# A hybrid convolution and attention network on one core: GpSimd's matrices for the next image in two parts, and another order of the steps

### What does this kernel compute?

```
x = x + bn(pointwise(gate * silu(bn(dwconv5x5(silu(bn(expand(x)))))))      # layer 0: 96 -> 576 channels -> 96;
                                                                           # kernels mixed per image from 4 experts by a router
x = x + local_attention(group_norm(x))      # layer 1: 7x7 window, cosine similarity, top 8, softmax, then an FFN
t = tokens(x)
t = t + fourier_mix(layer_norm(t))          # layer 2: 96 -> 192, FFT over 784 tokens, diagonal mix, inverse FFT, 192 -> 96
t = t + quantised_ffn(layer_norm(t))        #          96 -> 384 -> 96, values rounded to 8-bit floats
t = t + linear_attention(layer_norm(t))     # layer 3: 6 heads, no softmax
t = t + quantised_ffn(layer_norm(t))
```

### Which lines change?

GpSimd builds pairs 0 to 2 of the next image where it built all six, waits for VectorE's mixed projections (`wpw`), builds pairs 3 to 5, and in the next turn waits for the scaled projections (`wps`) before pairs 6 and 7. TensorE's second quantised contraction waits for two evictions of hidden banks at its start where it waited for three; each of its rows still waits for its own quantised activations. The first part of the inverse transform, the last expansion, the router and the convolution steps stand at other places in TensorE's program, and ScalarE empties its banks in the order that follows from it: group 5 of the convolution is emptied inside the softmax, and expansion 8 after the hidden layers of the second quantised part.

```diff
 # TensorE
                         def contract(l, p):
-                            pe.wait_ge(ready[f"ffn{l}_h16"], at[f"ffn{l}_h16"] + NQ)
+                            pe.wait_ge(ready[f"ffn{l}_h16"], at[f"ffn{l}_h16"] + NQ - l)
                             for n in range(NQ):
                                 pe.wait_ge(ready[f"ffn{l}_hq"], at[f"ffn{l}_hq"] + n + 1)
...
                         conv(10)
+                        rest(0)
                         excite(0)
-                        rest(0)
                         expand((4,))
...
-                        conv(17)
+                        conv(16)
...
-                        conv(26)
+                        conv(24)
...
-                        conv(38)
+                        conv(35)
...
-                        conv(40)
+                        conv(37)
...
-                                    conv(42)
+                                    conv(39)
...
                                 if t >= 2:
-                                    conv(42 + t)
+                                    conv(40 + t * 3 // 2 - 2)
...
-                        conv(53)
+                        conv(50)
                         rest(4)
+                        conv(60)
                         route(0)
-                        conv(61)
...
                                 if t == 1:
-                                    conv(62)
+                                    conv(64)
...
-                        conv(65)
+                        conv(67)
...
-                        conv(70)
+                        conv(71)
...
-                        conv(72)
+                        conv(73)
...
-                        conv(86)
+                        conv(85)
...
                         expand((0, 1))
                         inverse(1, range(NFT))
+                        inverse(0, (0,))
                         expand((2, 3))
                         rest(15)
-                        expand((8,))
+                        inverse(0, (1, 2))
                         rest(16)
                         rest(17)
-                        inverse(0, (0, 1))
+                        inverse(0, (3,))
                         rest(18)
-                        inverse(0, (2, 3))
+                        expand((8,))
                         rest(19)
 # ScalarE
                         rest(2)
+                        rest(3)
                         keep("C", (4,))
-                        rest(3)
                         if b:
                             act.wait_ge(ready["top_shifted"], at["top_shifted"] + 1)
                             A(e8[:], dif[:], ACT.Exp).then_inc(ready["top_exp"], 1)
+                        rest(4)
+                        if b:
                             act.wait_ge(ready["top_sum"], at["top_sum"] + 1)
                             A(l8[:], s8[:], ACT.Ln).then_inc(ready["top_log"], 1)
-                        rest(4)
-                        keep("C", (5,))
+                        if not b:
+                            keep("C", (5,))
                         if b:
                             act.wait_ge(ready["top_bias"], at["top_bias"] + 1)
                             for t in range(NT):
+                                if t == 4:
+                                    keep("C", (5,))
...
-                                    if (half_c, part) == (1, 1):
-                                        keep("C", (8,))
-                                if half_c == 0:
-                                    rest(12)
+                                    if part == 1:
+                                        if half_c == 0:
+                                            rest(12)
+                                        else:
+                                            keep("C", (8,))
...
                         rest(15)
-                        keep("E", (8,))
                         rest(16)
                         rest(17)
-                        rest(18)
                         if b:
                             act.wait_ge(ready["inverse"], at["inverse"] + 2)
                             A(odd_k[0], PB[0:C, 0, NEV:2 * NEV], ACT.Identity, scale=bnf[:, 0, 0:1]).then_inc(ready["odd_k"], 1)
+                        rest(18)
+                        keep("E", (8,))
                         silu_conv(range(NB - 1))
 # GpSimd, in matrices(ps, of_next)
                                     if p == 0:
                                         gp.wait_ge(ready["kerg"], at["kerg"] + 16 * RIN)
                                         if b:
                                             gp.wait_ge(ready["mixed"], at["mixed"] + 4)
+                                    if p == 3 and a:
+                                        gp.wait_ge(ready["wpw"], at["wpw"] + EXPERTS)
...
+                        if a and b:
+                            gp.wait_ge(ready["wps"], at["wps"] + 1)
                         matrices(range(WSLOTS, 8))
```

### What does the profiler show before the change?

How to read it: one execution, slowest core, us unless ns; L and a number is a source line. 1 busy time by engine, 2 the same in 40 slices (tenths; PEclk the granted TensorE clock), 3 DMA queues, 4 the chain that set the end, 5 groups by cost and what they waited for, 6 DMA issues and landing times. The chain is left out here.

```text
span 7024.4 us, 130226 instructions
## 1 busy us (share of the span) xinstructions
PE 6429.9 (92%) x47744; PEld 4431.2 (63%) x47744; DVE 4558.7 (65%) x14119; ACT 3638.2 (52%) x8525; POOL 2395.5 (34%) x2576
## 2 busy tenths in 40 slices
PE   5899999998999999899999989999999899999986
PEld 3666666666666666666666666666666666666664
DVE  1566666666666666576666666666666666676664
ACT  2455555555555555455555555555555555555553
POOL 3333333333333333333333333333333333333320
PEclk9999999999999999999999999999999999999996
DMA  4233233232332232332332323323323323323320
GB/s 95 53 65 69 54 72 69 55 72 56 65 74 56 64 75 57 63 74 52 69 71 53 71 58 64 74 56 65 73 56 65 74 58 63 74 58 63 73 45 6
DMA packets 775623, 443.87 MB, mean 63 GB/s; under 512 B 383985, under 2 KB 762115, under 8 KB 774946
## 3 DMA queue, kind: packets, MB, share of 16 engines
q1 hardware_dynamic: 774946, 435.15, 29.4%
HBM read 23.76 MB, written 19.27 MB: 6 GB/s over the span
## 5 line engine op out<-in xcount | busy, mean ns | idle before, releaser
L1477 POOL TENSOR_TENSOR wmat<-c_diag,kerg 128x320 f32<-128x320 f32 x2304 | 2045.9, 930 | 2422.2 <-issue 1260.8
L491 PE MATMUL PA<-hR,wmat 128*64 128x196 f32 x23040 | 2303.4, 345 | 128.2 <-PEq L1506 45.6
L491 PEld LDWEIGHTS PA<-hR,wmat 128*64 128x64 f32 x23040 | 1588.3, 141 | 805.5 <-issue 526.8
L869 ACT ACTIVATE accR<-PA 128x392 f32<-128x392 f32 x576 | 285.7, 496 | 764.9 <-PE PA L491 754.4
L553 PE MATMUL PB<-accC,wps 128*96 128x448 f32 (+3 forms) x1280 | 485.0, 521 | 1.2 <-DVE wps L1156 1.2
L1494 POOL TENSOR_TENSOR v<-enh,x 96x784 f32<-96x784 f32 x64 | 120.2, 1879 | 979.0 <-DVE enh L1373 979.0
L520 PE MATMUL PA<-xcur,c_exp_w 96*128 96x392 f32 x1024 | 420.2, 523 | 27.7 <-ACT h1p L879 20.6
L879 ACT ACTIVATE h1p<-PA,bn 128x392 f32<-128x392 f32 x512 | 338.5, 677 | 202.3 <-PE PA L520 192.6
L1205 DVE BATCH_NORM_STATS2 st<-PD 98x6 f32<-98x96 f32 x1536 | 271.2, 248 | 234.2 <-PE PD L560 234.2
L735 PE MATMUL PB<-big,vT 112*96 112x112 f32 (+1 forms) x2432 | 351.4, 287 | 68.1 <-ACT big L1051 68.1
L1335 DVE TENSOR_TENSOR big<-PC,c_mask 112x308 f32<-112x308 f32 (+2 forms) x448 | 200.5, 448 | 276.0 <-PE PC L698 268.6
(11 more groups left out here) (229 smaller groups left out, 11533.8 us busy)
## 6 DMA issues: line engine op xcount, KB each, us to landing
hR<-h1p SPq DMA_DIRECT2D x1024, 106.0 KB, 2.3
hR<-h1p SPq DMA_DIRECT2D x512, 212.0 KB, 4.9
accC<-accR SPq DMA_DIRECT2D x512, 196.0 KB, 3.5
hR<-h1x SPq DMA_DIRECT2D x512, 53.0 KB, 4.6
kerg<-kernp SPq DMA_DIRECT2D x512, 50.0 KB, 2.4
xcur<-in_x SPq DMA_DIRECT2D x64, 294.0 KB, 4.9
out_dram<-xw SPq DMA_DIRECT2D x64, 294.0 KB, 6.2
accC<-accR SPq DMA_DIRECT2D x128, 98.0 KB, 2.7
```

The lines of the kernel that those rows point to most:

```text
L491: ins = pe.matmul(PA[64 * t:64 * t + 64, bank("C", q), p % 2 * CW:(p % 2 + 1) * CW], wmat[:, p % WSLOTS, t, dx].rearrange("p c r -> p (c r ...
L869: A(accR[:, n % ASLOTS, :], src, ACT.Identity).then_inc(ready["kept"], 1)
L1477: m = gp.tensor_tensor(wmat[:, p % WSLOTS, t], cst["diag"][:].unsqueeze(1).unsqueeze(3).to_broadcast([128, K5, GC, ROUT]), taps.unsqueeze( ...
```

### How fast was the old version?

| | before |
|---|---|
| time, median of 3 runs | 7031.85 us (7021.62 to 7032.22) |
| profiled execution: its own time | 7026.16 us |
| profiled execution: span | 7024.4 us |
| TensorE matmul busy | 6429.9 us, 92% |
| VectorE busy | 4558.7 us, 65% |
| ScalarE busy | 3638.2 us, 52% |
| GpSimd busy | 2395.5 us, 34% |
| mean granted TensorE clock | 0.955 of full speed |

### What happened to the run time?

The kernel now needs 4.7% less time.

| | before | changed |
|---|---|---|
| time, median of 4 runs | 7026.74 us (7020.46 to 7032.22) | 6697.49 us (6692.1 to 6702.98) |
| ratio, 95% interval | | 0.9532 (0.9515 to 0.9548) |
| span of the profiled execution | 7024.4 us | 6697.9 us |
| TensorE matmul busy | 6429.9 us | 6343.4 us |
| span without a matmul (span less busy) | 594.5 us | 354.5 us |

The profiled spans differ by 326.5 us. Most of the second part goes with the granted clock, which has two levels, 1.2 and 2.4 GHz: a mean of 0.955 over 7024.4 us means some 630 us at the lower level, and 0.963 over 6697.9 us some 500.

The account below looks back on a forecast made before the run. TensorE, busy for 92% of the span, sets the time, and its waiting can be won: 2.4 plus 1.5 is 3.9 us times 62 images, some 240 us, so 6790 us, with 6700 to 6920 in 8 of 10 cases.

Parts of the forecast that it names:

- The image's end: Where TensorE's contraction waits for activations: splitting GpSimd's run frees VectorE, moved inverse and expansion steps fill the rest; 2.4 us per image.
- The selection: At the softmax: emptying the convolution bank inside it starts ScalarE's chain about 2 us earlier; 1.5 us per image.
- two further terms: Granted clock after stalls gives back about half a microsecond; redealt steps cost as much in new short waits; roughly cancel.
- the clock term: After TensorE's stalls the granted clock falls; fewer stalls should give back about half a microsecond.
- the two terms forecast: 2.4 us per image at the image's end and 1.5 in the selection, together 3.9 us per image.
- The slower way: Image's start: GpSimd's crowded pairs delay VectorE's output addition and sixth pair; TensorE waits 5 us per image, near 7100 us.

### Why the prediction missed its range

The kernel became 329 us faster (7026.74 to 6697.49 us), where some 240 us and a range down to 6700 us were forecast. The main cause: TensorE's waits at two places in each image are nearly gone. The waits for quantised activations at an image's end fell from 159.1 to 39.5 us, those in the selection from 111.8 to 1.6 us. Idle time as a whole fell by 240.0 us, and the same matmuls also run 86.5 us faster, most of it, by an estimate from the mean granted clock (0.955 before, 0.963 after), because that clock is at its lower level for less of the time.

**What bounds the kernel.** TensorE's waiting was named as what can be won, at an image's end and in the selection. That held for 240.0 of the 326.5 us between the profiled spans; the rest is faster matmuls. GpSimd's split (the next image's matrices built in two halves) and the selection's new order, put without the other changes into the old kernel, give 0.9533 of the old time, the whole change 0.9532.

**The image's end.** Foreseen was that VectorE's two additions would no longer be held by GpSimd's run of matrices. They take 1.04 us in place of 5.12. The Trainium skill, page SBUF — State Buffer, section Who interferes with whom, says that a VectorE instruction with two SBUF inputs contends with a GpSimd instruction that reads SBUF, and calls the port pair that they share an exclusive lock. The trace agrees: with the split taken out of the changed kernel the additions need 5.14 us again. The forecast gave 2.4 us per image, 149 us, to this and to the inverse and expansion steps moved ahead of the contraction. The split alone, put into the old kernel, gave 102 us (interval of its ratio 0.9809 to 0.9881). The moved inverse and expansion steps and the newly dealt convolution steps added nothing measurable: against the kernel with only the split and the selection's order, 59.5 us of idle time went, and 53.3 us came back as slower matmuls.

**A cost not foreseen.** Behind every twelve images, and more often at the program's two ends, lies a barrier, where every engine waits for all. The half of GpSimd's run that was put later now stands last there. TensorE's idle time at one barrier, in the kernel before:

```profile
1639.31 6.16 PE L491 MATMUL PA<-hR,wmat 128*64 128x196 f32 x40 [9.65 <-issue]
```

And in the changed kernel, with GpSimd's late half:

```profile
1554.18 5.20 POOL L1485 TENSOR_TENSOR wmat<-c_diag,kerg 128x320 f32<-128x320 f32 x6 [11.19 <-DVE wpw L1146]
...
1565.36 5.00 PE L491 MATMUL PA<-hR,wmat 128*64 128x196 f32 x40 [15.05 <-issue]
```

It is 5.4 us longer, about the late half's length. Over the program the waits behind barriers grew from 82.3 to 116.6 us, 34 us; in the changed kernel without the split they are 83.7 us.

**The selection.** The forecast was that ScalarE's chain starts about 2 us earlier, and that 1.5 us per image, 93 us, of TensorE's waits go with it. With the new order alone idle time did fall by about so much, 98.7 us. But that kernel was 208 us faster, since its matmuls took 98.6 us less.

**The step that failed** is the one that let two further terms cancel: "the granted clock falls after such stalls, which should give back about half a microsecond, and the redealt steps should cost as much". Over the whole change the matmuls took 86.5 us less, 1.4 us per image and not half of one, and no cost was left to set against it. New waits did come (34 us behind barriers, 13 for the second quantised part's input, 11 at the Fourier transform), but waits that no term named went in about the same amount (42 us at the expansion and at the linear attention's product, more in short ones). The direction of the clock term was right; its size was not read from a row. A row for a bound was at hand: a mean granted clock of 0.955 over 7024.4 us, with levels of 1.2 and 2.4 GHz, means some 630 us at the lower level, so up to some 315 us, 5 us per image, could be won there (an estimate).

That idle time fell by 240.0 us, 3.9 us per image, just the sum of the two terms forecast, is partly luck. The waits named at the image's end fell by 1.9 us per image where 2.4 was forecast for the place, those of the selection by 1.8 where 1.5 was forecast, and what else came and went happened to make up the rest.

**That the clock is a cause by itself** is shown, for the selection, by filling its waits in the kernel before with matmuls whose results nobody uses. ScalarE's and VectorE's chain stayed as it was, 138.1 us of matmuls were added, and the kernel became 24 us faster (0.9957, 0.994 to 0.9973). The matmuls behind those waits, which turn the attention weights and multiply them with the values (lines 725 and 735), took 62.1 us less; others took 32.5 us more. The mean granted clock in the two stretches of 4 us where they lie rose from 0.86 and 0.94 to 1.00. The Trainium skill, page TensorE: Matmul & The Clock Gate, Part 1: The HAM clock gate, has the clock gated between two levels by how busy the engine has recently been. The trace agrees in direction: the filled stretches kept the upper level. A stall's price is not fixed, though: behind the same selection waits these matmuls took 708.3 us before, 757.6 with the split alone and 673.3 with all changes but the selection's order. What decides between them is open.

**The slower way** that was named, GpSimd's later pairs holding up the image's start by 5 us, did not come. VectorE's output addition (line 1271 before) did grow from 0.97 to 1.54 us, as GpSimd's two pairs now run beside it, but TensorE waited for GpSimd's matrices once in the whole program, for 2.4 us.

### What carries over to other kernels?

A short stall of the bounding engine can cost twice: once as the wait and once as slower matmuls behind it. So read the granted clock of the stretch after the stall and price both before the sum is made, the second as a range. A GpSimd run that reads SBUF, laid across an addition of VectorE with both inputs in SBUF, held the addition until the run ended (4.65 us in place of 0.56); dividing the run helps, if its later half does not then stand last where all engines meet (34 us here). An order that removes waits in one place can come with a lower clock in another, and win nothing (59.5 us of idle time against 53.3 us of slower matmuls).

### What did the runs show of the hardware?

A VectorE addition lost to a whole run of GpSimd instructions, not to one of them. In the kernel before, GpSimd's run ended at 3023.83 us (3013.31 + 10.52) and the two additions, begun at 3019.61, ended at 3024.73. One alone takes 0.56 us; the first took 4.65, so it was held for some 4.1 us, between four and five instructions of 0.88 us (10.52 / 12), until the run ended.

Whether the clock falls behind idle time alone stays open. In the changed kernel the lower clock lies behind the matmuls of layer 0's gate, which have one column each and begin at 3087.02 us, and TensorE counts as busy without a break in the last three of the stretches shown (start and end; length; busy us of TensorE, weight loads, VectorE, ScalarE, GpSimd; granted clock; DMA share and GB/s):

```profile
3076.00:3080.00 4.00, 3.51 (x24) 2.12 (x23) 2.14 (x6) 3.40 (x6) 0.00 (x0) 1.00 0.64 167
3080.00:3084.00 4.00, 3.38 (x26) 1.57 (x24) 3.90 (x10) 4.00 (x9) 0.00 (x0) 1.00 0.63 170
3084.00:3088.00 4.00, 4.00 (x48) 3.04 (x44) 3.38 (x10) 3.35 (x8) 1.31 (x2) 1.00 0.36 98
3088.00:3092.00 4.00, 4.00 (x17) 2.36 (x16) 2.08 (x14) 2.08 (x4) 3.94 (x5) 0.84 0.01 2
3092.00:3096.00 4.00, 4.00 (x9) 1.54 (x8) 2.09 (x3) 3.07 (x6) 3.46 (x4) 0.73 0.27 63
```

In the two ahead of them it had worked 6.89 of 8 us. Whether that idle time or the gate's matmuls bring the fall was not told apart; the same gate matmuls in the kernel before go with a mean clock of 0.95 there, against 0.64 here.
